# A second set of PSUM places for the folds of the odd heads' memory weights

## Chip, cores and metric

One core of one Trainium2 chip runs the kernel. The metric is the device time of one execution in microseconds (us), as the median of several runs.

## What is computed

Two transformer layers on a state `x` of 2 x 1024 rows of 256 floats. The part that matters here is the step between the first attention and the Hopfield layer of eight heads (memory of 256 rows of 128):

```python
mn = layernorm(memory, g_mem, b_mem)
K = (mn @ Wk.T).reshape(N, H, hd).transpose(1, 0, 2)
V = (mn @ Wv.T).reshape(N, H, hd).transpose(1, 0, 2)
xi = Q.reshape(B, S, H, hd).transpose(0, 2, 1, 3)
beta = jnp.exp(log_beta)[None, :, None, None]
for _ in range(NUM_STEPS):
    scores = jnp.einsum('bhsd,hnd->bhsn', xi, K) * beta
    w = entmax15(scores)
    xi = jnp.einsum('bhsn,hnd->bhsd', w, V)
out = xi.transpose(0, 2, 1, 3).reshape(B, S, H * hd) @ Wo.T
```

The kernel multiplies weights together ahead of time, head by head: `to_scores` (Wq with K), `again` (V with K, for the repeated steps) and `to_out` (V with Wo). These products are the folds.

## The kernel before

Each engine runs its own queue in order, written out by hand, through a list of stages; behind each stage stands a barrier of all five engines. The engines wait for one another with counting semaphores. There is no planner: the order of the calls in `pe`, `act`, `dve` and `pool` is the order on the chip.

The stage `OutputAndMemory` (L1087) does two things. First, for 16 tiles of 128 rows, TensorE turns a tile of the heads' results and multiplies it by the output weights in the places `py` (three PSUM banks in turn); VectorE adds the product to `x` (L1225, count `added`). Then come the memory and the folds. The normalized memory is turned into `pa[0]`, VectorE scales it to `mt` (L1230), and for each of the 8 heads, h:

- `keys(h)` on TensorE (L1139, L1140) makes keys and values of head h in `pk` and `pv`, one bank each. ScalarE copies `pk` to `kt[h % 2]` (L1191), VectorE `pv` to `vt[h % 2]` (L1238). `keys(h)` waits until the copies of head h-1 are made, since it overwrites `pk` and `pv`.
- The fold of head h on TensorE (L1169) makes three products of 2 x 128 x 256 into the three places `pa[0]` to `pa[2]`, one bank each. Each f32 product goes as two passes, so a fold has 12 passes and `keys` 4.
- ScalarE copies `pa[0]` to `to_scores` (L1199; the traces call the tile `vals`, whose memory it shares) and `pa[1]` to `again` (L1200), count `a_out`; VectorE copies `pa[2]` to `to_out` (L1251), count `c_out`. Behind its copies each engine makes the `kt` or `vt` copy of head h+2. VectorE also normalizes two tiles of `x` (L1248) ahead of each `to_out`, and takes their row statistics (L181) behind it.

The queue of TensorE is `keys(0)`, `keys(1)`, fold 0, `keys(2)`, fold 1, and so on to `keys(7)`, fold 6, fold 7. Ahead of fold h stands:

```python
e.wait_ge(self.kt_made, h + 1)
e.wait_ge(self.vt_made, h + 1)
if h:
    e.wait_ge(self.a_out, 2 * h)
    e.wait_ge(self.c_out, h)
```

PSUM has eight banks: three for `py`, one each for `pk` and `pv`, three for `pa`. Behind this stage comes `Hopfield` (L1275), whose first work on TensorE is to turn the state and multiply it by `to_scores` (L1371).

Of the kernel before, what the change touches and what calls it, by code (L numbers as in the profile page):

```python
# [12 lines left out]
ALU = mybir.AluOpType  # L13
ACT = mybir.ActivationFunctionType
X_AXIS = mybir.AxisListType.X

P = 128
B, S, D = 2, 1024, 256
T = B * S
NT = T // P  # L20
# [6 lines left out]
HH, NM = 8, 256  # L27
# [16 lines left out]
class Kernel:  # L44


    def __init__(self, nc, ctx, ins, out):
        self.nc, self.ctx, self.ins, self.out = nc, ctx, ins, out
        self.scopes = [ctx]
        self.stages = []  # L50
        self.n = 0
        self.taken, self.free = [], []
        self.stage_end = self.sem("stage_end")
# [44 lines left out]
class Stage:  # L98
# [6 lines left out]
    def pe(self, e):  # L105
        pass

    def act(self, e):
        pass
# [23 lines left out]
def products(e, out, pairs):  # L133

    last = None
    for n, (lhsT, rhs) in enumerate(pairs):
        last = e.matmul(out, lhsT, rhs, start=n == 0, stop=n == len(pairs) - 1)  # L137
    return last
# [61 lines left out]
def half_root(k, e, var):  # L200

    return e.activation(var[:], var[:], ACT.Sqrt, bias=k.eps[:])
# [884 lines left out]
class OutputAndMemory(Stage):  # L1087
# [3 lines left out]
    def __init__(self, k):  # L1091
        self.k = k
        self.heads = k.heads
        with k.scope():
            self.w = k.sb("w", [P, DC, D])
            self.o = [k.sb("o", [P, D]) for _ in range(4)]
            self.ot = [k.sb("ot", [P, DC, P]) for _ in range(4)]
            self.mem = k.sb("mem", [P, MC, P])
            self.wq, self.wo = (k.sb(n, [P, HH, D]) for n in ("wq", "wo"))
            self.wk, self.wv = (k.sb(n, [P, HH, P]) for n in ("wk", "wv"))  # L1100
            self.gm, self.bm, self.beta = k.sb("gm", [P, 1]), k.sb("bm", [P, 1]), k.sb("beta", [P, HH])
            self.mx, self.mh, self.mm = Moments(k), Moments(k), Moments(k, MC, P)
            self.mn, self.mt = k.sb("mn", [P, MC, P]), k.sb("mt", [P, NM])
            self.kt, self.vt = [k.sb("kt", [P, NM]) for _ in range(2)], [k.sb("vt", [P, NM]) for _ in range(2)]

            self.py = [k.ps("py", [P, 2, D]) for _ in range(3)]
            self.pk, self.pv = k.ps("pk", [P, NM]), k.ps("pv", [P, NM])
            self.pa = [k.ps("pa", [P, 2, D]) for _ in range(3)]
        (self.w_loaded, self.loaded, self.o_made, self.turned, self.ot_made, self.y_in, self.added, self.mem_steps,
         self.mem_var, self.mem_root, self.beta_made, self.beta_halved, self.mem_normed, self.mem_turned, self.mt_made,  # L1110
         self.k_in, self.kt_made, self.vt_made, self.folded, self.a_out, self.c_out, self.x_steps, self.x_var,
         self.x_root, self.h_made, self.h_steps, self.h_squares, self.h_roots) = k.sems(
            "w_loaded loaded o_made turned ot_made y_in added mem_steps mem_var mem_root beta_made beta_halved mem_normed "
            "mem_turned mt_made k_in kt_made vt_made folded a_out c_out x_steps x_var x_root h_made h_steps h_squares "
            "h_roots")
# [8 lines left out]
    def pe(self, e):  # L1124
        k = self.k

        def turn(t):
            e.wait_ge(self.o_made, t + 1)
            if t >= 3:
                e.wait_ge(self.added, t - 2)  # L1130
            for c in range(DC):
                x = e.transpose(self.py[t % 3][:, 0, c * P:(c + 1) * P], self.o[t % 4][:, c * P:(c + 1) * P], k.ident[:])
            x.then_inc(self.turned, 1)

        def keys(h):
            if h:
                e.wait_ge(self.kt_made, h)
                e.wait_ge(self.vt_made, h)
            e.matmul(self.pk[:], self.wk[:, h, :], self.mt[:], start=True, stop=True)  # L1139
            e.matmul(self.pv[:], self.wv[:, h, :], self.mt[:], start=True, stop=True).then_inc(self.k_in, 1)  # L1140

        e.wait_ge(self.w_loaded, 16)
        turn(0)
        for t in range(NT):
            if t + 1 < NT:
                turn(t + 1)
            e.wait_ge(self.ot_made, t + 1)
            products(e, self.py[t % 3][:, 1], [(self.ot[t % 4][:, c, :], self.w[:, c, :])
                                               for c in range(DC)]).then_inc(self.y_in, 1)
        e.wait_ge(self.mem_normed, MC)  # L1150
        for m in range(MC):
            x = e.transpose(self.pa[0][:, 0, m * P:(m + 1) * P], self.mn[:, m, :], k.ident[:])
        x.then_inc(self.mem_turned, 1)
        e.wait_ge(self.loaded, 128)
        e.wait_ge(self.mt_made, 1)
        keys(0)
        for h in range(HH):
            b = h % 2
            if h + 1 < HH:
                keys(h + 1)  # L1160
            e.wait_ge(self.kt_made, h + 1)
            e.wait_ge(self.vt_made, h + 1)
            if h:
                e.wait_ge(self.a_out, 2 * h)
                e.wait_ge(self.c_out, h)
            for n, (lhsT, rhs) in enumerate(((self.wq[:, h], self.kt[b][:]), (self.vt[b], self.kt[b][:]),
                                             (self.vt[b], self.wo[:, h]))):
                for m in range(2):
                    x = e.matmul(self.pa[n][:, m, :], lhsT[:, m * P:(m + 1) * P], rhs, start=True, stop=True)  # L1169
            x.then_inc(self.folded, 1)  # L1170

    def act(self, e):
        k = self.k
        for t in range(NT):
            if t == 12:
                e.wait_ge(self.mem_var, 1)
                half_root(k, e, self.mm.var).then_inc(self.mem_root, 1)
                e.wait_ge(self.loaded, 128)
                e.activation(self.beta[:], self.beta[:], ACT.Exp).then_inc(self.beta_made, 1)
            e.wait_ge(self.turned, t + 1)  # L1180
            if t >= 4:
                e.wait_ge(self.y_in, t - 3)
            e.activation(self.ot[t % 4][:], self.py[t % 3][:, 0].rearrange("p (c q) -> p c q", c=DC),
                         ACT.Copy).then_inc(self.ot_made, 1)
        e.wait_ge(self.beta_halved, 1)

        def keys(h):
            e.wait_ge(self.k_in, h + 1)
            if h >= 2:
                e.wait_ge(self.folded, h - 1)  # L1190
            e.activation(self.kt[h % 2][:], self.pk[:], ACT.Copy, scale=self.beta[:, h:h + 1]).then_inc(self.kt_made, 1)  # L1191

        keys(0)
        keys(1)
        e.wait_ge(self.x_var, 1)
        half_root(k, e, self.mx.var).then_inc(self.x_root, 1)
        for h in range(HH):
            e.wait_ge(self.folded, h + 1)
            e.activation(k.to_scores[:, h], self.pa[0][:], ACT.Copy).then_inc(self.a_out, 1)  # L1199
            e.activation(k.again[:, h], self.pa[1][:], ACT.Copy).then_inc(self.a_out, 1)  # L1200
            if h + 2 < HH:
                keys(h + 2)
        e.wait_ge(self.h_squares, 2)
        half_root(k, e, k.hop_scale).then_inc(self.h_roots, 1)
        half_root(k, e, k.rms).then_inc(self.h_roots, 1)

    def dve(self, e):
        k = self.k
# [18 lines left out]
                e.wait_ge(self.added, t)  # L1227
                self.mx.start(e, k.x, of_x, [t - 1])
        e.wait_ge(self.mem_turned, 1)
        e.tensor_scalar(self.mt[:], self.pa[0][:, 0], self.gm[:], self.bm[:], ALU.mult, ALU.add).then_inc(self.mt_made, 1)  # L1230
        e.wait_ge(self.added, NT)
        self.mx.start(e, k.x, of_x, [NT - 1])

        def keys(h):
            e.wait_ge(self.k_in, h + 1)
            if h >= 2:
                e.wait_ge(self.folded, h - 1)
            e.tensor_copy(self.vt[h % 2][:], self.pv[:]).then_inc(self.vt_made, 1)  # L1238
# [7 lines left out]
        for h in range(HH):  # L1246
            for t in (2 * h, 2 * h + 1):
                e.tensor_scalar(k.h[:, t, :], k.x[:, t, :], self.mx.mean[:, t:t + 1], self.mx.var[:, t:t + 1],  # L1248
                                ALU.subtract, ALU.mult).then_inc(self.h_made, 1)
            e.wait_ge(self.folded, h + 1)  # L1250
            e.tensor_copy(k.to_out[:, h], self.pa[2][:]).then_inc(self.c_out, 1)  # L1251
            if h + 2 < HH:
                keys(h + 2)
            e.wait_ge(self.h_made, 2 * h + 2)
            self.mh.start(e, k.h, of_h, [2 * h, 2 * h + 1])
# [1274 lines left out]
```

## Time and profile before

| | us |
|---|---|
| median of 3 runs | 2183.28 |
| lowest, highest run | 2180.89, 2196.73 |
| the profiled execution | 2205.96 |
| its span on the engines | 2204.2 |

A profile shows one execution, the times several others. In its rows PE is TensorE's products and PEld its weight loads, DVE is VectorE, ACT ScalarE, POOL GpSimd and SP SyncE; L1169 is line 1169 of the kernel. All times count from the start of the span. "idle before" is how long the engine stood still ahead of an instruction, and the name behind the arrow what is taken to have ended that. The granted clock of TensorE (PEclk) is told as a share of full speed: 1.00 is 2.4 GHz, 0.50 is 1.2 GHz.

### The profile page before, as it was taken

Reading aid. Unit: us, or ns where it says so; the run is one execution under the profiler, and the core shown is the slowest. Engines: PE = TensorE matmul, PEld = TensorE weight load, DVE = VectorE, ACT = ScalarE, POOL = GpSimd, SP = SyncE. Lnnn points to the kernel's source line nnn. Section 1 sums busy time; section 2 is a strip of 40 time slices with the busy share of each in tenths; the row PEclk is TensorE's granted clock in tenths of the full one; section 3 lists DMA queues with packets and bytes.
Section 4 is the critical chain, followed back from the end, with each engine's and each line's share of the span. In section 5 each row is a group of like instructions: output and inputs, shape, how many; then the busy total and the mean of one; then the engine's idle time right before and its main releaser. Section 6 shows DMA issues by size and latency. Waiting matters only on the chain. (4 is left out here: it accounts for less than half of the span.)

```text
span 2204.2 us, 31789 instructions
## 1 busy us (share of the span) xinstructions
PE 1937.2 (88%) x10212; PEld 1385.4 (63%) x10258; DVE 1554.1 (71%) x3449; ACT 1292.4 (59%) x2904; POOL 604.0 (27%) x1161
## 2 busy tenths in 40 slices
PE   4978999999999888788888988886868899997998
PEld 3557566666656467566667776665755566655787
DVE  7665677777777166999996789998276577644554
ACT  3532476666666534799986789996441466674211
POOL 1003111111111204544454345543044011112400
PEclk9999699999999799888889998888987699998899
DMA  2543133223221010000000000000034222101000
GB/s 106 159 147 72 40 70 73 52 59 73 63 48 37 17 49 1 1 1 1 1 1 1 1 1 1 1 1 1 1 99 123 58 59 59 30 1 64 1 1 39
DMA packets 39029, 88.81 MB, mean 40 GB/s; under 512 B 10960, under 2 KB 13136, under 8 KB 37840
## 3 DMA queue, kind: packets, MB, share of 16 engines
q1 hardware_dynamic: 38864, 86.78, 15.3%
q8 instruction: 83, 1.36, 0.3%
q14 instruction: 82, 0.67, 0.1%
HBM read 59.09 MB, written 27.26 MB: 39 GB/s over the span
## 5 line engine op out<-in xcount | busy, mean ns | idle before, releaser
L1030 DVE TENSOR_REDUCE negmax<-px 128x2 f32<-128x1024 f32 (+1 forms) x480 | 518.3, 1115 | 186.9 <-PE px L952 155.3
L1010 ACT ACTIVATE probs<-pss 128x512 f32<-128x512 f32 (+3 forms) x1152 | 492.3, 495 | 256.5 <-PE pss L972 243.1
L972 PE MATMUL pss<-queries,keys 97*128 97x512 f32 (+3 forms) x1152 | 360.9, 393 | 6.5 <-ACT probs L1010 3.4
L952 PE MATMUL px<-keys,queries 96*128 96x512 f32 (+3 forms) x1152 | 349.9, 404 | 13.0 <-DMA keys<-rec_k 7.6
L1076 POOL TENSOR_SCALAR_AFFINE_SELECT probs<-probs 128x512 f32<-128x512 f32 x192 | 122.3, 637 | 623.2 <-ACT probs L1010 623.2
L1528 POOL TENSOR_SCALAR rp<-sw,tau 128x256 f32<-128x256 f32 x576 | 275.1, 508 | 64.2 <-DVE st L1674 57.2
L972 PEld LDWEIGHTS pss<-queries,keys 97*128 97x128 f32 x1152 | 200.7, 197 | 111.8 <-ACT probs L1010 54.0
L1356 PE MATMUL pt<-ident,sw 128*128 128x128 f32 x768 | 155.7, 342 | 114.3 <-ACT sw L1439 74.9
L952 PEld LDWEIGHTS px<-keys,queries 96*128 96x128 f32 x1152 | 214.6, 208 | 52.3 <-DVE negmax L1030 34.8
L1427 ACT ACTIVATE ra<-sw,neg 128x256 f32<-128x256 f32 x576 | 243.4, 518 | 1.6 <-DVE neg L1650 1.6
L1371 PE MATMUL pss<-again,sw 128*128 128x256 f32 x1024 | 242.1, 400 | 0.0
L986 PE MATMUL po<-probs,vals 128*32 128x512 f32 (+3 forms) x2304 | 226.0, 511 | 6.0 <-ACT weighed L1017 5.3
L1371 PEld LDWEIGHTS pss<-again,sw 128*128 128x128 f32 x1024 | 207.8, 205 | 30.9
L1356 PEld LDWEIGHTS pt<-ident,sw 128*128 128x128 f32 x768 | 105.3, 172 | 164.8 <-ACT sw L1454 157.4
L1674 DVE BATCH_NORM_STATS2 st<-rp 128x6 f32<-128x512 f32 x288 | 193.9, 675 | 3.0 <-POOL rp L1528 3.0
L1670 DVE BATCH_NORM_STATS2 st<-ra 128x6 f32<-128x512 f32 x288 | 189.5, 679 | 7.5 <-ACT ra L1427 7.1
L1454 ACT ACTIVATE sw<-sw,neg 128x256 f32<-128x256 f32 x384 | 167.8, 497 | 19.9 <-DVE neg L1650 19.9
L1439 ACT ACTIVATE sw<-pt 128x512 f32<-128x512 f32 x192 | 111.3, 585 | 73.7 <-PE pt L1356 73.7
L1684 DVE MAX8 top<-sw 128x8 f32<-128x256 f32 x384 | 131.8, 410 | 10.9 <-ACT sw L1447 10.9
L986 PEld LDWEIGHTS po<-probs,vals 128*32 128x32 f32 x2304 | 61.9, 112 | 109.3 <-ACT probs L1010 49.4
L1371 PE MATMUL pss<-vals,xt 128*128 128x256 f32 x512 | 120.0, 397 | 8.4 <-ACT sw L1447 8.4
L1383 PE MATMUL pz<-to_out,sw 128*128 128x256 f32 x512 | 121.5, 399 | 4.8 <-issue 4.2
(360 smaller groups left out, 2687.0 us busy)
## 6 DMA issues: line engine op xcount, KB each, us to landing
queries<-rec_q SPq DMA_DIRECT2D x128, 128.0 KB, 3.2
keys<-rec_k SPq DMA_DIRECT2D x96, 128.0 KB, 3.1
queries<-rec_q SPq DMA_DIRECT2D x128, 64.0 KB, 3.2
keys<-rec_k SPq DMA_DIRECT2D x96, 64.0 KB, 3.0
rec_q<-fs SPq DMA_DIRECT2D x16, 256.0 KB, 4.4
rec_k<-fs SPq DMA_DIRECT2D x16, 256.0 KB, 4.7
rec_q<-vals SPq DMA_DIRECT2D x16, 256.0 KB
rec_k<-vals SPq DMA_DIRECT2D x16, 256.0 KB
```

Source lines behind the costliest of these rows:

```text
L952: x = e.matmul(to[:, n, :], ops.qs[p][0:KROW, w + n, t * P:(t + 1) * P], keys[0:KROW, c:c + width], start=not shared, stop=n == bank[-1] i ...
L972: e.matmul(tl.pss[scores % 3][:, 512 - width:512], keys[0:KROW + 1, j * P:(j + 1) * P], ops.qs[p][0:KROW + 1, w, q1 - width:q1], start=Tru ...
L986: x = e.matmul(tl.po[32 * n:32 * n + 32, 512 - width:512], self.vals[:, u // H * QT + j, u % H, :], tl.probs[unit % self.ring][:, n, 512 - ...
L1010: e.activation(tl.probs[unit % self.ring][:, w, 512 - width:512], tl.pss[scores % 3][:, 512 - width:512], ACT.Exp).then_inc(self.exp_made, 1)
L1030: e.tensor_reduce(tl.negmax[g % 2][:, c // 512, w:w + number, t], self.parts_of(px, width, number), X_AXIS, ALU.max, negate=True).then_inc ...
L1356: x = e.transpose(self.pt[n % 2][:, 2 * h + c, :], self.view(g, q)[:, h, c * P:(c + 1) * P], k.ident[:])
L1371: x = e.matmul(self.pss[n % 2][:, h, :], lhsT, rhs[:, 4 * half + h, c, :], start=c == 0, stop=c == 1)
L1427: x = e.activation(self.ra[n % 7][:, :, h], self.view(g, q)[:, h, :], ACT.Relu, bias=self.neg[c][:, 2 * q + h:2 * q + h + 1])
L1454: x = e.activation(self.view(g, q)[:, h, :], self.view(g, q)[:, h, :], ACT.Relu, bias=self.neg[c][:, 2 * q + h:2 * q + h + 1])
L1528: x = e.tensor_scalar(self.rp[rp % 6][:, :, h], self.view(g, q)[:, h, :], -BIG, self.tau[c][:, 2 * q + h:2 * q + h + 1], ALU.min, ALU.max)
L1670: e.bn_stats(st[:, q, :], self.ra[self.bn_a % 7][:].rearrange("p n h -> p (n h)")).then_inc(self.ra_read, 1)
L1674: e.bn_stats(st[:, q, :], self.rp[self.bn_p % 6][:].rearrange("p n h -> p (n h)")).then_inc(self.rp_read, 1)
```

## The change

`pa` becomes a list of two sets of three places. The first set lies in banks of its own, as before. `py` is allocated in a scope of its own that is closed again, and the second set takes the same three banks. Fold h writes to set h % 2, and the copies read from it. Fold h now waits for the copies of fold h-2 instead of h-1. Since the second set lies where `py` was, TensorE waits for the last of the 16 adds (`added`) once, ahead of `keys(0)`.

```diff
-            self.py = [k.ps("py", [P, 2, D]) for _ in range(3)]
             self.pk, self.pv = k.ps("pk", [P, NM]), k.ps("pv", [P, NM])
-            self.pa = [k.ps("pa", [P, 2, D]) for _ in range(3)]
+            self.pa = [[k.ps("pa", [P, 2, D]) for _ in range(3)]]
+            with k.scope():
+
+                self.py = [k.ps("py", [P, 2, D]) for _ in range(3)]
+
+            self.pa.append([k.ps("pa", [P, 2, D]) for _ in range(3)])
...
-            x = e.transpose(self.pa[0][:, 0, m * P:(m + 1) * P], self.mn[:, m, :], k.ident[:])
+            x = e.transpose(self.pa[0][0][:, 0, m * P:(m + 1) * P], self.mn[:, m, :], k.ident[:])
         x.then_inc(self.mem_turned, 1)
         e.wait_ge(self.loaded, 128)
         e.wait_ge(self.mt_made, 1)
+        e.wait_ge(self.added, NT)
         keys(0)
...
-            if h:
-                e.wait_ge(self.a_out, 2 * h)
-                e.wait_ge(self.c_out, h)
+            if h >= 2:
+                e.wait_ge(self.a_out, 2 * h - 2)
+                e.wait_ge(self.c_out, h - 1)
...
-                    x = e.matmul(self.pa[n][:, m, :], lhsT[:, m * P:(m + 1) * P], rhs, start=True, stop=True)
+                    x = e.matmul(self.pa[b][n][:, m, :], lhsT[:, m * P:(m + 1) * P], rhs, start=True, stop=True)
...
-            e.activation(k.to_scores[:, h], self.pa[0][:], ACT.Copy).then_inc(self.a_out, 1)
-            e.activation(k.again[:, h], self.pa[1][:], ACT.Copy).then_inc(self.a_out, 1)
+            e.activation(k.to_scores[:, h], self.pa[h % 2][0][:], ACT.Copy).then_inc(self.a_out, 1)
+            e.activation(k.again[:, h], self.pa[h % 2][1][:], ACT.Copy).then_inc(self.a_out, 1)
...
-        e.tensor_scalar(self.mt[:], self.pa[0][:, 0], self.gm[:], self.bm[:], ALU.mult, ALU.add).then_inc(self.mt_made, 1)
+        e.tensor_scalar(self.mt[:], self.pa[0][0][:, 0], self.gm[:], self.bm[:], ALU.mult, ALU.add).then_inc(self.mt_made, 1)
...
-            e.tensor_copy(k.to_out[:, h], self.pa[2][:]).then_inc(self.c_out, 1)
+            e.tensor_copy(k.to_out[:, h], self.pa[h % 2][2][:]).then_inc(self.c_out, 1)
```

## Rows read from the trace of the kernel before

**Rows 1.** The page's first lines: span, and TensorE's busy time.
```profile
span 2204.2 us, 31789 instructions
...
PE 1937.2 (88%) x10212; PEld 1385.4 (63%) x10258; DVE 1554.1 (71%) x3449; ACT 1292.4 (59%) x2904; POOL 604.0 (27%) x1161
```

**Rows 2.** Busy time by stretch: us, PE busy (instructions), PEclk, DMA share, GB/s.
```profile
795.70:828.30 32.60, 28.05 (x123) 1.00 0.00 1
832.00:841.50 9.50, 6.50 (x17) 0.50 0.03 3
842.00:876.00 34.00, 34.00 (x165) 1.00 0.00 0
```

**Rows 3.** Waits in 795.7 to 828.4: total us, times, longest us.
```profile
PEld pa L1169 <- issue: 7.1, 7, 1.7
PE pa L1169 <- DVE vt L1238: 2.6, 5, 0.5
...
PE pa L1169 <- ACT again L1200: 1.4, 1, 1.4
...
PE pa L1169 <- DVE to_out L1251: 0.5, 1, 0.5
```

**Rows 4.** Timeline, copies of fold 2 and fold 3: start, length, instruction, idle before.
```profile
807.22 0.60 ACT L1199 ACTIVATE vals<-pa 128x512 f32<-128x512 f32 x1 [2.75 <-PE pa L1169]
807.22 0.69 DVE L1251 COPY to_out<-pa 128x512 f32<-128x512 f32 x1 [1.62 <-PE pa L1169]
...
807.72 0.59 ACT L1200 ACTIVATE again<-pa 128x512 f32<-128x512 f32 x1
808.09 0.42 DVE L1238 COPY vt<-pv 128x256 f32<-128x256 f32 x1 [0.17 <-PE pv L1140]
808.20 0.48 ACT L1191 ACTIVATE kt<-pk,beta 128x256 f32<-128x256 f32 x1
808.43 0.74 DVE L181 BATCH_NORM_STATS2 bn<-vals 128x6 f32<-128x256 f32 x2
808.53 0.73 PEld L1169 LDWEIGHTS pa<-kt,wq 128*128 128x128 f32 x4 [0.89 <-issue]
...
809.09 0.72 DVE L1248 TENSOR_SCALAR vals<-x,mean,var 128x256 f32<-128x256 f32 x2
809.29 0.84 PEld L1169 LDWEIGHTS pa<-kt,vt 128*128 128x128 f32 x4
...
811.01 0.41 PEld L1139 LDWEIGHTS pk<-mt,wk 128*128 128x128 f32 x2
...
812.74 0.73 PEld L1169 LDWEIGHTS pa<-kt,wq 128*128 128x128 f32 x4 [0.89 <-issue]
```

**Rows 5.** Timeline, first fold with the keys behind it, and last fold.
```profile
795.81 0.84 PEld L1169 LDWEIGHTS pa<-kt,wq 128*128 128x128 f32 x4
...
798.40 0.41 PEld L1139 LDWEIGHTS pk<-mt,wk 128*128 128x128 f32 x2
...
825.35 0.73 PEld L1169 LDWEIGHTS pa<-kt,wq 128*128 128x128 f32 x4 [1.74 <-issue]
...
827.18 1.03 PE L1169 MATMUL pa<-wo,vt 128*128 128x256 f32 x4
...
828.25 0.69 DVE L1251 COPY to_out<-pa 128x512 f32<-128x512 f32 x1 [2.21 <-PE pa L1169]
```

**Rows 6.** Timeline ahead of the folds: last add, `mt`, `keys(0)`.
```profile
792.00 0.40 DVE L1225 TENSOR_TENSOR x<-x,py 128x256 f32<-128x256 f32 x1
...
792.66 0.53 DVE L1230 TENSOR_SCALAR mt<-pa,gm,bm 128x256 f32<-128x256 f32 x1
...
793.30 0.30 PEld L1139 LDWEIGHTS pk<-mt,wk 128*128 128x128 f32 x2 [1.45 <-issue]
```

**Rows 7.** Timeline behind the barrier: weight loads of Hopfield's first 32 score passes.
```profile
836.09 9.62 PEld L1371 LDWEIGHTS pss<-vals,xt 128*128 128x128 f32 x32
```

## The prediction

> **What bounds the kernel now.** First the page, for the whole: TensorE is busy for 88% of the span, so what shortens TensorE's queue shortens the kernel [rows 1]. But the change lies in one short stage, and there the share says little. Second, the busy time by stretches: the eight folds run from 795.7 to 828.3 us, 32.6 us or 1.5% of the span; nothing outside can change directly. TensorE's granted clock is 1.00, which is 2.4 GHz, all through, with no DMA traffic to speak of [rows 2]. Third, the waits within this stretch: the weight loads of the folds sat idle 7 times, 7.1 us in all, and the products behind them name three different releasers [rows 3]. That is all there is to win, and the reader is to see which wait it is.
>
> Fourth, the timeline of one turn, fold 3 [rows 4]. Fold 2 has just ended when ScalarE and VectorE begin to copy it out at 807.22. ScalarE's second copy (`again`) starts at 807.72 and ends at 808.31; the first weight load of fold 3 starts 0.22 us later, at 808.53, after 0.89 us of idle. VectorE's `to_out` copy ended at 807.91, earlier. So the fold waits for the copies of the fold before, as the code says (`a_out`, `c_out`). The waits view blames `vt` (2.6 us, 5 times) instead [rows 3], since the `vt` copy at 808.09 ends last ahead of the fold. By the code that copy is the one for head 4, made behind the copies of fold 2; fold 3 needs that of head 3, made a turn earlier. It is a coincidence of time, and I take the copies as the releaser, as the view does for the last fold (1.4 us `again`).
>
> **The change part by part.** *The wait taken away.* Fold h now waits for the copies of fold h-2. Between the end of fold h-2 and fold h, TensorE has `keys(h)`, fold h-1 and `keys(h+1)` to do. One pass is a weight load and a product of 256 columns: eight of the later ones of fold 3 go from 809.29 to 811.01, 0.216 us each [rows 4]. A fold has 12 passes, 2.59 us (795.81 to 798.40 for the first [rows 5]); `keys` has 4, 0.86 us. A turn is then 16 passes, 3.45 us, if TensorE never waits; now it is 812.74 - 808.53 = 4.21 us [rows 4]. Six turns end in a gap of 0.89 and the last, which has no `keys` behind it, in one of 1.74: together 7.1, the row of the waits.
>
> *The sum.* Not all of a gap is won. In a stream the loads stand some 0.03 us apart anyway, and after a gap the four first loads take 0.73 rather than 0.84 [rows 4], 0.11 saved by the restart. Gain = 7.1 - 7 x (0.03 + 0.11) = 6.1 us. By another way: fold 0 at 795.81, `keys(2)` at 798.40, fold 1 at 799.26, five more turns of 3.45 to fold 6 at 816.5, fold 7 at 819.1 instead of 825.35 [rows 5]: 6.2 earlier, less 0.1 for the restart of the last fold: 6.1 again.
>
> *What is late next.* After a fold ends, ScalarE needs 0.98 us to the start of its `kt` copy and 0.48 for it, 1.46 us per turn; VectorE is done with its four jobs 809.81 - 807.22 = 2.59 us after [rows 4]. Both are under 3.45: 2.0 and 0.86 us to spare. `keys(h+1)` needs the `kt` and `vt` copies of head h, ready 1.46 us after fold h-2 ends and wanted some 3.4 after. Fold 7 follows fold 6 by 2.59 only, but there VectorE has no `vt` copy and needs about 2.0. So TensorE itself is the limit, then VectorE.
>
> *Two engines in PSUM.* The copies of one set now run beside products into the other. The nearest rows: `to_out` takes 0.69 us at 807.22, beside `keys` products into other banks, and 0.69 at 828.25 beside an idle TensorE [rows 4, 5]. So nothing is added. The other bound: were a copy longer, up to VectorE's 0.86 us to spare would still cost nothing.
>
> *The new wait* on `added` before `keys(0)`. VectorE's last add into `x` starts at 792.00, ahead of the `mt` job at 792.66 on the same in-order queue, and TensorE already waits for `mt` [rows 6]. The cost is between zero and one more handover like that from the end of `mt` (793.19) to the load at 793.30, 0.11 us. I take zero. Without that cover it would be the rest of one add, under 0.4 us. Behind it on TensorE stands only `keys(0)`.
>
> *The places.* `py` and the first set of `pa` lie at other banks; the same instructions run, in the same order, with no DMA added and none moved past another on SyncE or GpSimd.
>
> *The end of the stage.* Behind fold 7 stand the same copies and row statistics, and then a barrier. Nothing else finishes later, so the next stage, Hopfield, begins 6.1 us earlier. The profiled execution took 2205.96 us (span 2204.2); it would take 2199.9. It is 1.0% above the median of the runs, 2183.28, and I take the same 6.1 us off that: **2177.2 us**, 0.28% less.
>
> **The clock behind the stage.** TensorE idles at the stage change, and the granted clock is 0.50 (1.2 GHz) from 832.0 to 841.5, 1.00 after 842 [rows 2]. The first 32 score passes take 9.62 us [rows 7] where 32 x 0.216 = 6.9 would do, so this costs 2.7 us now. The idle stretch keeps its length, but where the clock rises in it may shift: between 2.7 us gained and about as much lost. I take zero.
>
> **The rivals.** *No gain: the view is right, and the fold waits for `vt`.* Then the time stays at 2183.3. For it: five of seven products name `vt` [rows 3]. Against it: the count that fold 3 waits for is reached a turn before, and folds 1 and 7 name copies of the fold before (`to_out`, `again`), and the load comes the same 0.2 us behind `again` there. The same result would follow if a copy chain of 3.45 us or more took over; the rows give 2.59 at most. The Trainium skill, page "TensorE: Matmul & The Clock Gate", section "HAM oscillation — how this bites in real kernels", tells of a kernel in which double buffering in PSUM gave no further gain (126.6 to 125.5 us). By that experience this change would leave the time at 2183; here the trace shows the gap that a second set fills, so I do not go by it. Chance 0.10.
>
> *Slower: half clock goes on in Hopfield's first scores.* Place: the score passes after 836. Price: a pass at half clock costs 0.216 us more. It decides from 6.1 / 0.216 = 28 more passes at half clock, some 12 us beyond 842; with 45, about 20 us, it is +9.7 - 6.1, and the time 2187. For it: the clock does fall there now. Against it: it rises with TensorE busy from 836 on, after the same idle time as before. Chance 0.07.
>
> *Slower: half clock in the fold loop itself.* All 120 passes would cost 25.9 us more: 2203; it decides from the same 28 passes. Against it: 1.00 throughout with seven gaps in it [rows 2], and the change closes gaps. The Trainium skill, same page, section "A second HAM failure mode: psum-queue depth-cycling", describes a kernel whose clock went back and forth while it cycled through PSUM banks, from short idles between groups. By that rule this loop would come out near 2203; the trace has the short idles before the change and no fall. Chance 0.02.
>
> *More gain: the clock rises sooner after the barrier.* Up to 2.7 us more: 2174.5. Chance 0.07.
>
> **How the numbers follow.** The rest, 0.74, is the forecast of 2177.2, its own range 2174.5 to 2180 by the clock bounds. The range: above, no gain plus 2.7 us of clock, 2186, and the smaller half of the slower case, so 2187. Below, the lowest run shown (2180.9) less 6.1 less 2.7 is 2172; the three runs lie up to 13 us from their median, so I go as far as 2169. Leaving out no more than 2 in 10 seems right with that. About 1%, 22 us, is what a measurement of this kernel can tell from no change. No case here reaches it; only the spread of the runs could: faster 0.02, within 1% 0.96, slower 0.02.
>
> **What would show it.** In the profile after: the weight loads of the folds without idle (7.1 us to under 0.5); fold starts 3.45 us apart; the last fold, now from 825.35 to 828.21 [rows 5], ending near 822.1; copies unchanged at 0.60, 0.59 and 0.69; VectorE idle some 0.9 us before `to_out` instead of 1.62; Hopfield's first pass 6.1 us earlier. Wrong it would be if the gap stayed and named `vt`, if copies grew beside the products, if the granted clock fell under 1.00 in the folds, or if the 6.1 us turned up again as a longer half-clock stretch behind the barrier.

## The result, and the profile after

| | us |
|---|---|
| changed kernel, median of 20 runs | 2183.69 (2175.09 to 2195.36) |
| kernel before, median of 20 runs | 2192.44 (2180.89 to 2205.21) |
| ratio, with 95% interval | 0.9959 (0.9942 to 0.9976) |
| profiled execution, span | 2191.9 (before 2204.2) |

The change is faster by 0.41%, 8.7 us between the medians, with an interval of 0.24 to 0.58%. The forecast of 6.1 us, 0.28%, lies within it; the class, within 1%, is the one given a chance of 0.96. The three runs shown ahead of the prediction had a low median: over 20 runs the kernel before has 2192.4, not 2183.3. So the forecast of 2177.2 stood on a base 9.2 us too low, and the median after, 2183.7, lies within the stated range but above the forecast's own range of 2174.5 to 2180.

The page after, its span and TensorE's busy time, as in [rows 1]; the busy time hardly moved.
```profile
span 2191.9 us, 31834 instructions
...
PE 1932.3 (88%) x10258; PEld 1382.7 (63%) x10258; DVE 1553.7 (71%) x3449; ACT 1292.2 (59%) x2904; POOL 604.9 (28%) x1161
```
Busy time by stretch, the folds and what follows the barrier (us, PE busy, PEclk, DMA share, GB/s), beside [rows 2]:
```profile
796.20:822.80 26.60, 26.39 (x123) 1.00 0.00 1
826.00:836.00 10.00, 6.61 (x24) 0.66 0.02 3
836.00:870.00 34.00, 34.00 (x165) 1.00 0.00 0
```
The waits within the folds, beside [rows 3]: no row for TensorE or its weight loads is left. The other engines wait for it, and it no longer waits for them.
```profile
ACT vals L1203 <- PE pa L1173: 14.0, 8, 2.0
DVE to_out L1255 <- PE pa L1173: 5.6, 7, 0.9
```
The timeline of the same turn as in [rows 4], copies of fold 2 and weight loads of fold 3, and then the first and the last fold as in [rows 5]:
```profile
796.32 0.84 PEld L1173 LDWEIGHTS pa<-kt,wq 128*128 128x128 f32 x4
...
806.23 0.60 ACT L1203 ACTIVATE vals<-pa 128x512 f32<-128x512 f32 x1 [2.00 <-PE pa L1173]
806.23 0.69 DVE L1255 COPY to_out<-pa 128x512 f32<-128x512 f32 x1 [0.87 <-PE pa L1173]
...
806.67 0.84 PEld L1173 LDWEIGHTS pa<-kt,wq 128*128 128x128 f32 x4
806.72 0.59 ACT L1204 ACTIVATE again<-pa 128x512 f32<-128x512 f32 x1
...
810.13 0.84 PEld L1173 LDWEIGHTS pa<-kt,wq 128*128 128x128 f32 x4
...
821.35 0.84 PEld L1173 LDWEIGHTS pa<-wo,vt 128*128 128x128 f32 x4
...
822.63 0.69 DVE L1255 COPY to_out<-pa 128x512 f32<-128x512 f32 x1 [0.60 <-PE pa L1173]
```
Fold 3 loads its first weights at 806.67, while `vals` and `to_out` of fold 2 are still being copied and before `again` begins. The turn is 810.13 - 806.67 = 3.46 us instead of 4.21. The copies keep their lengths of 0.60, 0.59 and 0.69 us. From the first load of fold 0 to the last `to_out` copy it is 822.63 - 796.32 = 26.31 us; before it was 828.25 - 795.81 = 32.44 [rows 5]. Locally, then, 6.13 us were won.

Behind the folds the way to Hopfield's first weight load is as long as it was: 834.47 - 828.25 = 6.22 us before, 828.86 - 822.63 = 6.23 after (first before, then after).
```profile
834.47 0.29 PEld L1395 LDWEIGHTS pz<-ident,xn 128*128 128x128 f32 x2 [6.67 <-POOL xn L1511]
```
```profile
828.86 0.29 PEld L1399 LDWEIGHTS pz<-ident,xn 128*128 128x128 f32 x2 [6.67 <-POOL xn L1515]
```

The two profiles differ by 12.3 us, twice as much. In the changed one the folds even begin 0.5 us later, so 12.3 + 0.5 - 6.1 = 6.7 us lie behind them. Most of that is in the Hopfield stage: SyncE, which has nothing to do there after two loads, waits at its end for this long (total, times, longest; first before, then after):
```profile
SPq L2424 <- SPq L2424: 762.9, 1, 762.9
```
```profile
SPq L2428 <- SPq L2428: 757.0, 1, 757.0
```
Hopfield's code is the same, but it took 5.9 us less. Whether the change did that, or one execution differs so from the next, was the open question behind the result.

### The profile page after: what moved, and what is told of

The parts are those of the page before. It is cut to its first block and busy times, and to the rows that moved or that the text cites. A ratio compares the mean times of both kernels' runs of the same rounds, so it can differ in the third digit from the quotient of the medians.

```text
span 2191.9 us, 31834 instructions
## 1 busy us (share of the span) xinstructions
PE 1932.3 (88%) x10258; PEld 1382.7 (63%) x10258; DVE 1553.7 (71%) x3449; ACT 1292.2 (59%) x2904; POOL 604.9 (28%) x1161
```

## Experiments

Theory: a fold waited for the copies of the fold before, so a second set wins 6.1 us in the folds and nothing elsewhere. Rivals: the gain comes from the banks; the fold waited for `vt`; Hopfield gains from the earlier start. e1 to e4 and e9 were timed once each, 2186.8 to 2197.9 us, which lies within the spread of the kernel before, so of them only the profile counts. The measures below are read from each run's own profile: the folds (first load of fold 0 to start of the last `to_out` copy), the way from that copy to Hopfield's first weight load, Hopfield's first 32 score passes, and SyncE's wait through Hopfield.

| kernel | folds | to first load | 32 passes | Hopfield |
|---|---|---|---|---|
| before | 32.44 | 6.22 | 9.62 | 762.9 |
| changed | 26.31 | 6.23 | 8.00 | 757.0 |
| changed, once more (e10) | 26.32 | 6.24 | 9.00 | 759.8 |
| two sets, old wait (e1) | 32.44 | 6.23 | 9.43 | 762.5 |
| before, `vt` late (e2) | 32.44 | 6.23 | 8.20 | 757.4 |
| before, wait per place (e3) | 28.25 | 6.24 | 8.65 | 759.2 |
| before, wait and signal per product (e4) | 26.32 | 6.23 | 9.60 | 762.6 |
| before, waits swapped (e9) | 31.86 | 6.23 | 8.59 | 758.1 |
| changed, early statistics (e5) | 26.32 | 3.53 | 9.33 | 758.9 |
| e4, early statistics (e8) | 26.31 | 3.53 | 8.64 | 758.9 |

**e1: two sets, but the old wait.**
```diff
-            if h >= 2:
-                e.wait_ge(self.a_out, 2 * h - 2)
-                e.wait_ge(self.c_out, h - 1)
+            if h:
+                e.wait_ge(self.a_out, 2 * h)
+                e.wait_ge(self.c_out, h)
```


> Two sets of places, but fold h waits for the copies of fold h-1 again. Theory (the fold waited for the copies of the fold before): six idles of 0.89 us and one of 1.74 before the weight loads come back, 7.1 us in all, and the stretch from the first load of fold 0 to the end of fold 7 is 32.4 us as before, not 26.3. Rival (the other banks, or the place of py, made the gain): the idles stay away and the stretch stays at 26.3 us.

The folds took 32.44 us, and the idles were back at 0.89, as in these two loads of e1, a turn of 4.21 us apart:
```profile
797.41 0.73 PEld L1173 LDWEIGHTS pa<-kt,wq 128*128 128x128 f32 x4 [0.89 <-issue]
...
801.62 0.73 PEld L1173 LDWEIGHTS pa<-kt,wq 128*128 128x128 f32 x4 [0.89 <-issue]
```
So the whole gain hangs on the wait; the other banks by themselves give nothing.

**e2: the `vt` copy later.** In the kernel before, VectorE takes the row statistics first and then copies `vt`.
```diff
             e.tensor_copy(k.to_out[:, h], self.pa[2][:]).then_inc(self.c_out, 1)
-            if h + 2 < HH:
-                keys(h + 2)
             e.wait_ge(self.h_made, 2 * h + 2)
             self.mh.start(e, k.h, of_h, [2 * h, 2 * h + 1])
+            if h + 2 < HH:
+                keys(h + 2)
```


> The kernel before with VectorE's vt copy put behind the row statistics, so that it ends about 0.65 us later in a turn; the copies of a fold stay where they are. Theory (a fold waits for the copies of the fold before, the vt named by the waits view is that of a later head): turns stay at 4.21 us, idles at 0.89, the stretch of the folds at 32.4 us, and the waits view names another releaser than vt. Rival (a fold waits for the vt copy just ahead of it): six turns grow by 0.65 us each to 4.86, the stretch to 36.3 us.

The timeline of one turn of e2:
```profile
794.82 0.59 ACT L1200 ACTIVATE again<-pa 128x512 f32<-128x512 f32 x1
...
795.59 0.41 DVE L1238 COPY vt<-pv 128x256 f32<-128x256 f32 x1
795.63 0.73 PEld L1169 LDWEIGHTS pa<-kt,wq 128*128 128x128 f32 x4 [0.89 <-issue]
795.66 1.10 PE L1169 MATMUL pa<-kt,wq 128*128 128x256 f32 x4 [0.52 <-ACT again L1200]
```
`vt` now ends at 796.00, after the fold has begun at 795.63, and idle and turn are unchanged. With the false candidate out of the way, the waits view of e2 names a copy of the fold before in all seven cases, `again` in six and `to_out` in one:
```profile
PEld pa L1169 <- issue: 7.1, 7, 1.7
PE pa L1169 <- ACT again L1200: 4.0, 6, 1.4
...
PE pa L1169 <- DVE to_out L1251: 0.5, 1, 0.5
```
So the five entries for `vt` in [rows 3] were a coincidence of time, and the prediction read them rightly from the code.

**e3: one set, a wait per place.** In the kernel before, the wait moves into the loop over the three products.
```diff
-            if h:
-                e.wait_ge(self.a_out, 2 * h)
-                e.wait_ge(self.c_out, h)
             for n, (lhsT, rhs) in enumerate(...
+                if h:
+                    e.wait_ge(*((self.a_out, 2 * h - 1), (self.a_out, 2 * h), (self.c_out, h))[n])
                 for m in range(2):
```


> The kernel before, one set of places, but each of a fold's three products waits only for the copy out of its own place. Theory: the first product waits for ScalarE's first copy alone, which ends 0.49 us before its second, so each of seven idles shrinks by 0.49 us (0.89 to 0.40), the turn to 3.72 us and the stretch of the folds from 32.4 to 29.0 us. Rival (vt is the releaser, or all places must be free): 32.4 us as before.

The direction was right, the size a little small: idles of 0.29 instead of 0.40, folds of 28.25 us instead of 29.0. The profile of e3 shows why: the load follows the end of its copy (795.72 + 0.60 = 796.32) by 0.11 us, not by the 0.22 seen before.
```profile
795.72 0.60 ACT L1198 ACTIVATE vals<-pa 128x512 f32<-128x512 f32 x1 [2.16 <-PE pa L1168]
...
796.43 0.73 PEld L1168 LDWEIGHTS pa<-kt,wq 128*128 128x128 f32 x4 [0.29 <-issue]
```

**e9: the two waits in the other order.** Looking for that 0.11 us.
```diff
             if h:
-                e.wait_ge(self.a_out, 2 * h)
                 e.wait_ge(self.c_out, h)
+                e.wait_ge(self.a_out, 2 * h)
```


> The kernel before with the two waits for the copies in the other order, first VectorE's count, then ScalarE's. ScalarE's copy ends last in nearly every turn; behind it the next weight load came 0.22 us later with the order of before, 0.11 us later where a wait for ScalarE's count was the last one ahead of the product. Theory (a wait that stands behind the one that is waited on costs 0.11 us more, though its count is reached): idles 0.78 instead of 0.89 us, turn 4.10 us, stretch of the folds 31.6 us. Rival (the handover does not depend on the order): 0.89, 4.21, 32.4 us.

Folds 2 to 6 have an idle of 0.78, the load 0.12 us behind `again` (793.30 to 793.42):
```profile
792.71 0.59 ACT L1200 ACTIVATE again<-pa 128x512 f32<-128x512 f32 x1
...
793.42 0.73 PEld L1169 LDWEIGHTS pa<-kt,wq 128*128 128x128 f32 x4 [0.78 <-issue]
```
Fold 1, where `to_out` is the last copy to end, has 0.96 instead of 0.89. Hence 31.86 us and not quite 31.6. Here, at least, a wait written behind the one that decides costs about 0.1 us although its count is reached.

**e4: one set, a signal per product.** On top of e3 each product tells its end, and each copy waits for its own product.
```diff
-            x.then_inc(self.folded, 1)
+                x.then_inc(self.folded, 1)
...
-            e.wait_ge(self.folded, h + 1)
+            e.wait_ge(self.folded, 3 * h + 1)
             e.activation(k.to_scores[:, h], self.pa[0][:], ACT.Copy).then_inc(self.a_out, 1)
+            e.wait_ge(self.folded, 3 * h + 2)
             e.activation(k.again[:, h], self.pa[1][:], ACT.Copy).then_inc(self.a_out, 1)
...
-            e.wait_ge(self.folded, h + 1)
+            e.wait_ge(self.folded, 3 * h + 3)
             e.tensor_copy(k.to_out[:, h], self.pa[2][:]).then_inc(self.c_out, 1)
```


> As the kernel before with one set of places and a wait per place, and in addition each product tells its own end, so that its copy starts while the next product of the same fold still runs. Theory (what costs is that no copy starts before the whole fold ends): the first two copies have ended when the keys passes are through, the third is wanted only eight passes later, so the idles go to zero with one set: turn 3.45 us, stretch 26.3 us, as with two sets. Rival (two sets are needed for products and copies to overlap, or copies slow down beside products into neighbouring places): idles of 0.4 us or more stay, the stretch is 29 us or more.

26.32 us, with no idle left, without a second set. The timeline of e4:
```profile
798.45 0.60 ACT L1198 ACTIVATE vals<-pa 128x512 f32<-128x512 f32 x1 [0.39 <-PE pa L1168]
...
799.31 0.60 ACT L1200 ACTIVATE again<-pa 128x512 f32<-128x512 f32 x1 [0.27 <-PE pa L1168]
...
800.17 0.69 DVE L1251 COPY to_out<-pa 128x512 f32<-128x512 f32 x1 [0.87 <-PE pa L1168]
```
The three copies start 0.86 us apart, each behind its product; only `to_out` is left when the fold ends, and its place is wanted last. The lack was thus not of PSUM: one wait for three copies and one signal for three products kept every place locked. Of the 6.12 us the wait per place alone gave 4.19 (e3), the signal per product on top of it 1.93; a signal per product with the old wait was not run. The Trainium skill, page "Perfetto Trace Analysis", section "Matmuls", advises rotating independent groups of products through different banks, so that copies out of one overlap the next. The change against e1 agrees (32.44 to 26.31); e4 gets the same from three banks, between products of one fold.

**e5 and e8: the tail.** With the folds bound by TensorE, VectorE has 0.87 us a turn to spare, and behind fold 7 stands a chain of VectorE alone. e5 is the changed kernel with three tiles of statistics in a turn instead of two (folds 1 to 4), their closing arithmetic ahead of fold 7's copy, and ScalarE's roots behind fold 6.
```diff
+        bounds = (0, 2, 5, 8, 11, 14, NT, NT, NT)
         for h in range(HH):
-            for t in (2 * h, 2 * h + 1):
+            tiles = range(bounds[h], bounds[h + 1])
+            for t in tiles:
...
-            e.wait_ge(self.h_made, 2 * h + 2)
-            self.mh.start(e, k.h, of_h, [2 * h, 2 * h + 1])
-        self.mh.finish(e, of_h, self.h_squares)
+            if tiles:
+                e.wait_ge(self.h_made, bounds[h + 1])
+                self.mh.start(e, k.h, of_h, tiles)
+            if h == HH - 2:
+                self.mh.finish(e, of_h, self.h_squares)
...
-        e.wait_ge(self.h_squares, 2)
-        half_root(k, e, k.hop_scale).then_inc(self.h_roots, 1)
-        half_root(k, e, k.rms).then_inc(self.h_roots, 1)
+            if h == HH - 2:
+                e.wait_ge(self.h_squares, 2)
+                half_root(k, e, k.hop_scale).then_inc(self.h_roots, 1)
+                half_root(k, e, k.rms).then_inc(self.h_roots, 1)
```


> The changed kernel, with VectorE's normalizing and row statistics done three tiles a turn instead of two, so that they end two folds early; their closing arithmetic stands ahead of fold 7's copy, and ScalarE's two roots ahead of its last copies. Theory (with TensorE the limit in the folds, VectorE has about 0.87 us a turn to spare, and the tail behind fold 7 is a chain of VectorE): the folds still take 26.3 us, and the way from the end of fold 7 to Hopfield's first turn shrinks from 6.3 to about 3.4 us, so 2.9 us less than the changed kernel, 9.0 less than before, ratio to before 0.996. The clock behind the barrier: if the shorter idle time keeps it at 1.00, the first 32 score passes take 6.9 instead of 8.0 to 9.6 us, and 1 to 3 us more are won. Rival (VectorE becomes the limit): idles appear before the weight loads of folds 2 to 5, and the stretch grows beyond 26.3 us by what the tail wins.

> One set of places with a signal and a wait per product, and the early statistics of the run above. Theory (a second set is worth nothing once copies start product by product): same as the run above, folds 26.3 us, end of fold 7 to Hopfield's first turn 3.4 us, ratio to before 0.996. Rival (VectorE's longer turns make its copy late for the single place): idles before the third product of some folds, stretch 27 us or more.

Both keep 26.3 us in the folds, so VectorE did not become the limit even at three tiles a turn. The way to Hopfield's first load shrank from 6.23 to 3.53 us, 2.7 won where 2.9 were expected. The timeline of e5:
```profile
820.30 0.18 DVE L1271 TENSOR_TENSOR rms<-mean,var 128x16 f32<-128x16 f32 x1
820.80 0.69 DVE L1259 COPY to_out<-pa 128x512 f32<-128x512 f32 x1 [0.33 <-PE pa L1173]
821.41 0.24 DVE L1274 RECIPROCAL hop_scale<-hop_scale 128x16 f32<-128x16 f32 x1
821.57 0.19 DVE L1274 RECIPROCAL rms<-rms 128x16 f32<-128x16 f32 x1
...
824.33 0.29 PEld L1404 LDWEIGHTS pz<-ident,xn 128*128 128x128 f32 x2 [3.97 <-POOL xn L1520]
```
The hope for the clock was not met. TensorE stands idle for 3.6 us now (820.8 to 824.3), and the granted clock falls all the same:
```profile
822.00:824.00 2.00, 0.00 (x0) 1.00 0.09 5
824.00:826.00 2.00, 1.14 (x4) 0.58 0.00 0
826.00:828.00 2.00, 2.00 (x7) 0.50 0.03 8
```
The 32 passes took 9.33 and 8.64 us. Against the kernel before, e5 measured 0.9941 (0.9917 to 0.9965, 9 runs) and e8 0.9974 (0.9945 to 1.0002, 12 runs). By the profile both win the same 8.8 us (6.1 + 2.7), 0.40%, which lies in both intervals; that one is better than the other is not shown. Nor do the times part e5 from the changed kernel; the 2.7 us are seen in the profile alone.

**e10: the changed kernel once more**, beside the kernel before on the same chip.

> The changed kernel once more, beside the kernel before and the two runs above on one chip. Theory (6.1 us are won in the folds and nothing else changes; the rest of the difference between the two profiles is the spread of executions in stages whose code is the same): folds 26.3 us again, ratio to before 0.997. Rival (the earlier start of Hopfield shortens it by some 6 us as well): Hopfield takes about 757 us again and the ratio is 0.994 to 0.995.

Folds 26.32 us, Hopfield 759.8 us, ratio 0.9969 (0.9948 to 0.9991). The ratio fits 0.9972, which 6.1 us would give. The table answers the question on Hopfield: with folds as long as before or nearly so it took 762.9, 762.5, 757.4 and 758.1 us; with shorter folds 757.0, 759.8, 759.2, 762.6, and 758.9 twice. That is a spread of 5.5 us on the one side and 5.6 on the other. Ahead of the folds executions differ by more: the changed kernel began them at 796.3 us in its first profile and at 785.4 in e10, the kernel before at 795.8, and e2, with the same code up to there, at 782.9. No second gain is shown, and a small one, up to about the ends of the intervals, is not excluded.

## Why the prediction was right

- *Which wait is the releaser.* Right, and against the view's name for five of seven: e1 and e2.
- *The gain in the folds, 6.1 us.* Measured 6.13. Turn 3.46 (forecast 3.45), no idle before the loads left.
- *Copies beside products cost nothing.* Right: 0.60, 0.59 and 0.69 us as before. In the changed kernel only `again` still runs when the other set is written; e4 bears it out for `vals` and `again`, 0.60 us each beside products into the next place.
- *The new wait costs nothing.* Right: the idle ahead of `keys(0)` [rows 6] is 1.41 us after, 1.45 before.
- *VectorE next, 0.86 us to spare.* The row shows 0.87 idle before `to_out`.
- *The end of the stage.* Right: 6.22 us to Hopfield's first load before and 6.23 after, so the 6.1 us reached the next stage.
- *The same clock behind the barrier, within 2.7 us.* The 32 passes took 8.00 and 9.00 us after, 9.62 before, 8.20 to 9.60 in the other kernels with the same idle time. That is a spread; an effect of the change is not seen in it.
- *From the local gain to the time.* Here a step missed: "I take the same 6.1 us off that" put the gain on a median of three runs that was 9.2 us below that of 20, and called 2174.5 to 2180 the forecast's own range. That width held clock bounds at one place only; the spread of whole executions, over 20 us for either kernel, belonged in it. The wider range of 2169 to 2187 took it in. By the time alone the rival of no gain, 2183.3 us, would even lie nearer to the measured 2183.7 than the forecast does, but that comes from the low base. The ratio, 0.9959 with an interval that leaves out 1, and the folds in the profile speak against that rival.
- *The rivals.* The rival of no gain was out with the first profile: the gap is closed. The experience of the Trainium skill ("TensorE: Matmul & The Clock Gate", "HAM oscillation — how this bites in real kernels"), no further gain from double buffering in PSUM, did not carry over: here the idles stood in front of TensorE's next products, 7.1 us of them, and they went. Half clock in the folds did not come: 1.00 throughout. Nor did it last longer behind the barrier, where 8.00 and 9.00 us stand against 9.62.

## What to carry to other kernels

Where the same gap recurs ahead of a group of products, ask of the code which count really decides, and test it by making the other candidate late; a name in the waits view is only what ended last. A second set of places closes such a gap, but one signal per product with a wait per place did the same here without those three banks. Gains of a few us in a kernel whose executions spread by 20 us are read from the stretch in the profile, not from medians of few runs.

## Not expected of the hardware

The handover from a finished copy to the next weight load took 0.22 us with the deciding wait in front of another one, and 0.11 to 0.12 us with it last (e3, e9). It is no general price: ahead of `keys(0)` the added wait stands behind the one that decides, and the idle was not longer (1.41 us in all four profiles with that wait, 1.45 or 1.46 in the six without). What makes the difference stays open. And after 3.6 us without products at the barrier the granted clock stood at 0.50 (e5, 826 to 828 us), as it did after 6.2 us in the kernel before; of the 2.7 us of idle time saved there, none came back as clock.
